# Expert blocks with gate and up weights stationary, weights copied per block by VectorE, result writes on SyncE's queue

## The edit

Gate and up use the weights as the stationary operand and the turned rows as the moving one, in four products of 128 columns, so that the result comes out with the hidden unit on the partition, and VectorE's product writes `hT` directly; the transpose of the product (`hh`) and its copy are gone. The stationary operand is read from one of three fixed buffers `wgu` (in `CW`, unused at that time), to which VectorE copies an expert's gate and up weights (128x512 float32) up to three blocks ahead, with the expert's number in a register. ScalarE copies the down product to `yb` in place of VectorE, and SyncE's queue writes it to `YG`, between the transfers of `Xm`. Banks are renumbered, the pipeline is one turn shorter, and two of the shared expert's residual additions, the mask steps and the spread of the slots move.

```diff
+            for m in range(NB):                                    # SyncE
+                sp.wait_ge(s.y_sb, m + 1)
+                sp.dma_start(YG[m * 128:(m + 1) * 128, :], yb[:, m % 4, :]).then_inc(yg_out[m % 4], 16)
+                if m < 16:
+                    c = m // 4
+                    if m % 4 == 0:
+                        sp.wait_ge(s.sh_res, c + 1)
+                    for j in range(2 * (m % 4), 2 * (m % 4) + 2):
+                        dst = Xm.rearrange("b (h j) d -> j b h d", j=HD0)[j]
+                        sp.dma_start(dst[:, 4 * c:4 * c + 4, :], X[j * B:(j + 1) * B, 4 * c:4 * c + 4, :]).then_inc(s.xm_out, 16)
+                if m == 20:
+                    sp.wait_ge(s.xm_out, 4 * HD0 * 16)
+                if m >= 20 and m % 3 == 2 and (m - 20) // 3 < 8:
+                    c = (m - 20) // 3
+                    sp.dma_start(X[:, 2 * c:2 * c + 2, :], Xm[2 * c:2 * c + 2].rearrange("b s d -> s b d")).then_inc(s.xin, 16)
...
-                m = n - 4                                          # ScalarE
+                m = n - 2
                 if m >= 0:
-                    act.wait_ge(s.y_sb, m + 1)
-                    act.dma_start(YG[m * 128:(m + 1) * 128, :], yb[:, m % 4, :]).then_inc(yg_out[m % 4], 16)
+                    act.wait_ge(s.y_blk, m + 1)
+                    if m >= 4:
+                        act.wait_ge(yg_out[m % 4], 16 * (m // 4))
+                    nc.scalar.activation(yb[:, m % 4, :], bank(Y_BANKS[m % 2])[:, 0:D], ACT.Copy).then_inc(s.y_sb, 1)
...
-                    for k in range(DK):                            # TensorE
-                        ins = mm(bank(2 + m % 2)[:, 0:2 * I], xgT[:, m % 2, k, :], WGU[:, k, bass.ds(e, 1), :].rearrange("p e c -> p (e c)"),
-                                 start=(k == 0), stop=(k == DK - 1))
+                    pe.wait_ge(s.picked_w, m + 1)
+                    for z in range(2):
+                        for k in range(DK):
+                            ins = mm(bank(GU_BANKS[m % 2])[:, z * I:(z + 1) * I], wgu[m % 3][:, k, z * I:(z + 1) * I],
+                                     xgT[:, m % 2, k, :], start=(k == 0), stop=(k == DK - 1))
...
-                    tr(bank(4 + m % 2)[:, 0:I], hh[:, m % 2, :], ident).then_inc(s.h_xp, 1)
...
+            def pick(n):                                           # VectorE
+
+                e = dve.value_load(eid[0:1, n:n + 1], min_val=0, max_val=E - 1)
+                if n >= 3:
+                    dve.wait_ge(s.gu_ready, n - 2)
+                nc.vector.tensor_copy(wgu[n % 3], WGU[:, :, bass.ds(e, 1), :].rearrange("p k e c -> p k (e c)")).then_inc(s.picked_w, 1)
...
+            for n in range(NB):
+                dve.wait_ge(s.silu, n + 1)
+                if n >= 2:
+                    dve.wait_ge(s.y_blk, n - 1)
+                tt(hT[:, n % 2, :], sg[:, n % 2, :], bank(GU_BANKS[n % 2])[:, I:2 * I], ALU.mult).then_inc(s.h_ready, 1)
+                if n == 1:
+                    shared_residual(3)
+                if n + 3 < NB:
+                    pick(n + 3)
+                if 5 <= n < 29 and n % 2:
+                    mask((n - 5) // 2 // 3, (n - 5) // 2 % 3)
```

More of the change, by code:

```diff
@@ L28 @@
 EARLY = 10
+GU_BANKS, Y_BANKS = (2, 5), (3, 4)
 UP_BANKS = ((0, 1), (3, 4))
@@ L137, in flamingo_kernel @@
         sg = XNf[:, 1536:1792].rearrange("p (u d) -> p u d", u=2)
-        hh = XNf[:, 1792:2048].rearrange("p (u d) -> p u d", u=2)
         hT = XNf[:, 2048:2304].rearrange("p (u d) -> p u d", u=2)
@@ L147, in flamingo_kernel @@
         picked = CWf[:, 1024:1536].rearrange("p (v t e) -> p v t e", v=2, t=NT)
+        wgu = [CWf[:, lo:lo + 512].rearrange("p (k c) -> p k c", k=DK) for lo in (0, 512, 1536)]
         blk1 = RT[:, 1024:1024 + 16 * NB].bitcast(bf16).rearrange("p (v t n) -> p v t n", v=2, t=NT)
@@ L310, in flamingo_kernel @@
         s.slots = sem("slots")
-        s.h_T = sem("h_T")
-        s.h_xp = sem("h_xp")
+        s.picked_w = sem("picked_w")
         s.slotsB = sem("slotsB")
@@ L425, in _ @@
                 sp.dma_start(dst, src.rearrange("(h p) c -> p h c", p=128)).then_inc(s.ab_w, 16)
[L427 to L437, removed]
+            for m in range(NB):
[13 more added lines that the diff above has]
+                    sp.dma_start(X[:, 2 * c:2 * c + 2, :], Xm[2 * c:2 * c + 2].rearrange("b s d -> s b d")).then_inc(s.xin, 16)
             for a in range(2):
@@ L520, in _ @@
                 shared_parts(g)
-            for n in range(NB + 4):
+            for n in range(NB + 2):
                 if n < NB:
@@ L533, in _ @@
                         act.wait_ge(s.h_ready, m - 1)
-                    nc.scalar.activation(sg[:, m % 2, :], bank(2 + m % 2)[:, 0:I], ACT.Silu).then_inc(s.silu, 1)
-                m = n - 4
+                    nc.scalar.activation(sg[:, m % 2, :], bank(GU_BANKS[m % 2])[:, 0:I], ACT.Silu).then_inc(s.silu, 1)
+                m = n - 2
                 if m >= 0:
-                    act.wait_ge(s.y_sb, m + 1)
-                    act.dma_start(YG[m * 128:(m + 1) * 128, :], yb[:, m % 4, :]).then_inc(yg_out[m % 4], 16)
+                    act.wait_ge(s.y_blk, m + 1)
+                    if m >= 4:
+                        act.wait_ge(yg_out[m % 4], 16 * (m // 4))
+                    nc.scalar.activation(yb[:, m % 4, :], bank(Y_BANKS[m % 2])[:, 0:D], ACT.Copy).then_inc(s.y_sb, 1)
             def latent(g, c):
@@ L799, in spread @@
                 pe.wait_ge(s.spread, 1)
-                pe.wait_ge(s.h_ready, NB)
+                pe.wait_ge(s.sh_res, 4)
                 for v in range(4):
-                    ins = mm(bank(3)[:, v * B:(v + 1) * B], SP4[:, v, :], cf[:, C_B:C_B + B], start=True, stop=True)
+                    ins = mm(bank(6)[:, v * B:(v + 1) * B], SP4[:, v, :], cf[:, C_B:C_B + B], start=True, stop=True)
                 ins.then_inc(s.spread_ps, 1)
@@ L807, in _ @@
             experts = {}
-            for n in range(NB + 3):
+            for n in range(NB + 2):
                 if n < NB:
@@ L822, in _ @@
                 if 0 <= m < NB:
-                    e = pe.value_load(eid[0:1, m:m + 1], min_val=0, max_val=E - 1)
-                    experts[m] = e
+                    experts[m] = pe.value_load(eid[0:1, m:m + 1], min_val=0, max_val=E - 1)
+                    pe.wait_ge(s.picked_w, m + 1)
                     pe.wait_ge(s.xg_T, m + 1)
@@ L835, in _ @@
                     if m >= 2:
-                        pe.wait_ge(s.h_T, m - 1)
-                    tr(bank(4 + m % 2)[:, 0:I], hh[:, m % 2, :], ident).then_inc(s.h_xp, 1)
[L838 to L843, removed]
                         pe.wait_ge(s.y_sb, m - 1)
-                    mm(bank(6 + m % 2)[:, 0:D], hT[:, m % 2, :], WD[:, bass.ds(experts.pop(m), 1), :].rearrange("p e d -> p (e d)"),
+                    mm(bank(Y_BANKS[m % 2])[:, 0:D], hT[:, m % 2, :], WD[:, bass.ds(experts.pop(m), 1), :].rearrange("p e d -> p (e d)"),
                        start=True, stop=True).then_inc(s.y_blk, 1)
@@ L977, in _ @@
             for c in range(2):
-                if c:
+                if c == 0:
+                    pe.wait_ge(s.y_sb, NB)
+                else:
                     pe.wait_ge(s.kr_w, 1)
@@ L987, in _ @@
                 ins.then_inc(s.ab_ready, 1)
-            pe.wait_ge(s.y_sb, NB)
+            pe.wait_ge(s.slotsB, 1)
             for c in range(4):
@@ L1478, in _ @@
             dve.wait_ge(s.slots, 1)
-            for g in range(1, 4):
-                shared_residual(g)
+            def pick(n):
[3 more added lines that the diff above has]
+                nc.vector.tensor_copy(wgu[n % 3], WGU[:, :, bass.ds(e, 1), :].rearrange("p k e c -> p k (e c)")).then_inc(s.picked_w, 1)
+            dve.wait_ge(s.moe_w, 5 * 16)
+            shared_residual(1)
+            pick(0)
+            pick(1)
+            shared_residual(2)
+            pick(2)
             def mask(c, step):
@@ L1641, in _ @@
             dve.wait_ge(s.spread_ps, 1)
-            nc.vector.tensor_copy(slotB[:, :, :], bank(3)[:, 0:2 * B].rearrange("p (v b) -> p v b", v=2))
-            nc.vector.tensor_copy(wcB[:, :, :], bank(3)[:, 2 * B:4 * B].rearrange("p (v b) -> p v b", v=2)).then_inc(s.slotsB, 1)
+            nc.vector.tensor_copy(slotB[:, :, :], bank(6)[:, 0:2 * B].rearrange("p (v b) -> p v b", v=2))
+            nc.vector.tensor_copy(wcB[:, :, :], bank(6)[:, 2 * B:4 * B].rearrange("p (v b) -> p v b", v=2)).then_inc(s.slotsB, 1)
             dve.wait_ge(s.slotsB, 1)
```

## The program it belongs to

```python
probs = softmax(xt @ Wr.T + bias)              # 2048 tokens, 16 experts
topk_val, topk_idx = top_k(probs, 2)
w = topk_val / (sum(topk_val) + 1e-9)
g = einsum('th,ehi->tei', xt, Wg)              # h = 256, i = 128
u = einsum('th,ehi->tei', xt, Wu)
y = einsum('tei,eih->teh', silu(g) * u, Wd)
routed = einsum('tke,tk,teh->th', one_hot(topk_idx), w, y)
shared = silu(xt @ sWg) * (xt @ sWu) @ sWd
return routed + shared
```

## The kernel as it stood

| | us |
|---|---|
| median of three runs | 592.73 |
| profiled execution, its time / its span | 593.39 / 591.5 |
| TensorE busy over the span | 543.8 (92%) |
| in 180 to 240 us: TensorE / VectorE / ScalarE / GpSimd busy, of 60 | 58.35 / 33.13 / 25.10 / 27.23 |
| granted TensorE clock in that stretch | 1.00 |
| a block's VectorE work: product 0.29, copy to `hT` 0.28, copy to `yb` 0.41 | |
| a block's ScalarE work: copy to `xgT` 0.38, silu 0.28 | |
| GpSimd's issue of one gather (L1226) | 0.94 |
| gather's issue to landing over the stage, min/median/max (from the readers of `Xn`) | 1.7/3.7/7.5 |
| VectorE, 128x1536 float32 from SBUF to SBUF (L1593), one | 1.012 |
| the same line, 128x1364, mean of two | 1.929 |
| mask steps on VectorE (L1486, L1489, L1491), each | 0.68, 0.68, 0.42 |

### Its profile

How to read it: one execution, slowest core, us unless ns; L and a number is a source line. 1 busy time by engine, 2 the same in 40 slices (tenths; PEclk the granted TensorE clock), 3 DMA queues, 4 the chain that set the end, 5 groups by cost and what they waited for, 6 DMA issues and landing times.

```text
span 591.5 us, 11191 instructions
## 1 busy us (share of the span) xinstructions
PE 543.8 (92%) x3726; PEld 409.8 (69%) x3726; DVE 445.3 (75%) x1061; ACT 298.0 (50%) x901; POOL 254.6 (43%) x343
## 2 busy tenths in 40 slices
PE   1899899969999989789999999899999999999996
PEld 0677678647888865457677877678777888875554
DVE  4889997896664546799689899998678764457764
ACT  2711212512344426447779755677765775435542
POOL 3767882176555506523147536684444331000000
PEclk9999999989999999989999999999999999999999
DMA  7992001727777664501011000010000000000011
GB/s 229 355 309 80 30 25 46 180 97 207 203 213 210 157 120 140 167 1 49 1 30 36 10 1 11 28 37 1 1 1 2 1 1 2 1 1 19 27 37 63
DMA packets 41775, 46.26 MB, mean 78 GB/s; under 512 B 13038, under 2 KB 34872, under 8 KB 41720
## 3 DMA queue, kind: packets, MB, share of 16 engines
q1 hardware_dynamic: 30744, 28.50, 16.0%
q0 software_dynamic: 3792, 10.36, 7.5%
q10 hardware_dynamic: 7184, 6.69, 3.4%
HBM read 33.06 MB, written 12.48 MB: 77 GB/s over the span
## 4 chain that ended last, share of the span: by engine, by line
PE 72%; DVE 16%; ACT 5%; issue 3%; DMA 3%; DVEq 0%; ACTq 0%
PE PS L954 8%; PE PS L829 7%; PE PS L686 6%; PE PS L1033 5%; PE PS L934 4%; PE PS L925 4%; PE PS L945 4%; PE PS L889 4%; PE PS L908 3%; PE PS L891 3%; PE PS L845 3%; PE PS L1047 3%; PE PS L705 2%; DVE WE L1545 2%; DVE AR L1454 2%
## 5 line engine op out<-in xcount | busy, mean ns | idle before, releaser
L608 ACT ACTIVATE WE<-PS,R 128x128 f32<-128x128 f32 x256 | 89.9, 377 | 74.9 <-DVE R L1664 74.7
L1262 POOL TENSOR_TENSOR WE<-WE 64x512 f32<-64x512 f32 x22 | 37.1, 1688 | 77.1 <-PE PS L925 58.7
L686 PE MATMUL PS<-AR 128*128 128x336 f32 (+1 forms) x192 | 52.7, 427 | 17.8 <-DMA AR<-Z 13.2
L1226 POOL DMA_INDIRECT XN<-Xn,tok x47 | 44.7, 951 | 35.4 <-PE PS L814 29.8
L686 PEld LDWEIGHTS PS<-AR 128*128 128x128 f32 x192 | 36.9, 199 | 29.6 <-issue 20.3
L608 ACT ACTIVATION_READ_ACCUMULATOR WE<-PS,R 128x1 f32 x256 | 55.3, 216 | 0.0
L1177 POOL TENSOR_TENSOR AR<-CT 128x224 f32<-128x224 f32 (+6 forms) x105 | 46.7, 481 | 12.9 <-PE PS L686 12.9
L829 PE MATMUL PS<-WE,XN 128*128 x188 | 49.9, 388 | 1.9 <-ACT XN L527 1.5
L925 PEld LDWEIGHTS PS<-AR,WE 128*128 128x128 f32 x352 | 46.3, 192 | 2.1 <-issue 0.7
L1664 DVE TENSOR_REDUCE R<-PS 128x4 f32<-128x512 f32 x64 | 41.1, 683 | 8.4 <-PE PS L908 7.6
L925 PE MATMUL PS<-AR,WE 128*128 128x128 f32 x352 | 46.4, 275 | 0.0
(11 more groups left out here) (220 smaller groups left out, 1288.5 us busy)
## 6 DMA issues: line engine op xcount, KB each, us to landing
YG<-XN ACTq DMA_DIRECT2D x47, 128.0 KB, 3.4
X<-in_x SPq DMA_DIRECT2D x4, 512.0 KB, 5.9
AR<-Z SPq DMA_DIRECT2D x4, 512.0 KB, 8.9
WE<-in_Wd SPq DMA_DIRECT2D x1, 2048.0 KB, 13.9
Xn<-XN SPq DMA_DIRECT2D x16, 128.0 KB, 1.7
AR<-in_Wo SPq DMA_DIRECT2D x1, 2048.0 KB, 10.6
Xm<-X SPq DMA_DIRECT2D x32, 64.0 KB
X<-Xm SPq DMA_DIRECT2D x8, 256.0 KB, 3.8
```

The costliest lines, as they stand in the source:

```text
L608: ins = nc.scalar.activation(P[:, u % 2, i, :], bank(a)[:, b * 128:(b + 1) * 128], ACT.Exp, bias=nm[:, u % 2, i:i + 1], accum_out=rs[:, u ...
L686: ins = mm(dst, T[:, h, (lo - k) * 128:(lo - k + 1) * 128], kv[:, h % 2, k, n0:n0 + n], start=(k == 0), stop=(k == lo))
L1226: pool.indirect_dma_start(out=xg[:, n % 4, :], out_offset=None, in_=Xn, in_offset=bass.IndirectOffsetOnAxis(ap=tok[:, n:n + 1], axis=0)).t ...
```

## A guess before measuring

TensorE's own sequence was taken to bound the expert stage. 592.7 us, less 4.2 for shorter turns and 1 for the drain, plus 1 for late gathers and writes, gave 588.5 us, range 585 to 594.

## Measured

The edit saved 0.51% of the run time.

The changed kernel takes 0.9949 of the time of the kernel before (95% interval 0.9926 to 0.9971). The medians are 591.64 us against 595.28 us, 20 runs each; the kernel before was at 592.73 us when it was timed first, so times of different sittings are not set against each other here, only ratios. The ratio is a gain of 3.0 us on 592.7 (1.7 to 4.4); the two medians alone give 0.9939, inside the interval.

A forecast was written before the change was run, and what follows sets the result against it.

The forecast's parts named there:

- shorter turns: Expert stage: a block on TensorE falls from 1.63 to 1.54 us, 0.09 us less, or 4.2 us over 47.
- a shorter drain: End of the expert stage: shorter by the transpose, its copy and their handovers, about 1 us.
- late gathers and writes: Expert stage: late gathers, and result writes behind row reloads on one queue, cost about 1 us together.
- The direction: Whole kernel: faster by over 0.2% chance 0.70, within 0.2% 0.13, slower 0.17.
- the bound: Expert stage: TensorE bounds it, four pieces a block with no wait between them, 1.63 us in sum.
- a gather of 5.1 us fits: Late in the expert stage: 5.1 us landing plus about 0.65 us, 5.75 us, must fit four blocks, 6.2 us then.
- Weights stationary: Gate and up products: eight 128-column instructions at 0.11 us take 0.89 us, against 0.87 for four of 256.
- The turns and the drain together: Expert stage: 4.2 us saved over 47 blocks, and about 1 us in the drain.
- VectorE and ScalarE: Expert stage: VectorE's copy 0.35 us, or nearer 0.7, under 1.54 us a block; ScalarE some 1.1 us; neither ends last.
- The way to a slower kernel: VectorE's copy and GpSimd's descriptor writing collide: copy over 1 us, 1.75 us a block, about 598 us; slower chance 0.17.
- The write queue: Expert stage: result writes behind row reloads on one queue, with late gathers, cost about 1 us together.

## Looking back

### Why the prediction came out as it did

The prediction was that the kernel takes 588.5 us where it took 592.7, from 4.2 us for shorter turns and about 1 us for a shorter drain, less about 1 us for late gathers and writes. The change gained 3.0 us (ratio 0.9949, interval 0.9926 to 0.9971). The plain difference of the measured 591.6 us and the 592.7 us of the first timing is only 1.1 us, but the same old kernel had a median of 595.3 us beside the new one, so the ratio is the measure used here. The direction and the bound held; the term for late gathers was too small, 1 us where it was 2.4, and the reckoning behind it, that a gather of 5.1 us fits, was wrong for the last blocks.

**What bounds the stage.** The prediction took TensorE's own sequence, with no wait in it, as the bound. That held until the gathers of the unfilled blocks came late. A turn, which is TensorE's work on one block, fell from 1.63 to 1.54 us. The main cause of the measured gain is the transpose that TensorE no longer does in each of 47 turns: with a transpose of 0.11 us a turn put back and everything else of the change kept, the turn was 1.65 us and the kernel took 1.0004 (0.9976 to 1.0031) of the time before.

**Weights stationary.** Eight 128-column instructions with their own weights were to take 0.89 us, by the attention scores of the same shape, against 0.87 for four of 256 columns. They took 0.89 us. The Trainium skill's page "TensorE: Matmul & The Clock Gate", section "LDWEIGHTS (loading the stationary operand)", puts a weight load at P/1.2 ns for P columns, an estimate of 107 ns for 128; the pace in the trace agrees, with eight loads and their products in 0.89 us, 0.11 us each, while a single load there takes longer by itself (138 to 144 ns, ahead of the transposes of a block). The loads ran beside the products, and the swap cost 0.02 us a turn, not more.

**The turns and the drain together** were to save 5.2 us. Where no gather was late, with different rows read for the unfilled blocks in both kernels, the stage was 81.6 us before the change and 76.5 us after it, 5.1 us less: 4.3 up to the last block's transposes and 0.8 behind them. The sum was right there, as far as one profile of each kernel tells: from block 1 to block 41, ahead of the blocks whose rows were made different, two profiles of the old kernel differ by 0.9 us.

**VectorE and ScalarE.** VectorE's copy was put at 0.35 us, or near 0.7 when GpSimd contends; it took 0.45 us on average, and about 0.5 us more went by before it, where the program loads the expert's number into a register. ScalarE's new copy took 0.38 us. TensorE's weight loads waited for VectorE's copy once, 0.3 us, in 142 to 200 us. The way to a slower kernel, a copy of over 1 us that sets 1.75 us a turn, did not come about.

**The write queue.** All result writes now go through SyncE's queue, behind the row reloads, and ScalarE never waited for a write to land. The Trainium skill, "Trainium Kernel Development and Optimization", section "Key Constraints", says that transfers issued from SyncE, ScalarE and GpSimd all run on the same 16 DMA engines, and that issuing from several of them saves issue time alone; no run here moves the writes alone, and the trace agrees as far as it goes, as with different rows for the unfilled blocks the turns stayed at 1.54 to 1.59 us to the end with all writes on that one queue.

**The step that failed** is "late gathers, and result writes behind the row reloads on one queue, should cost about 1 us together". It held a median landing of 5.1 us plus 0.65 us to the issue against the 6.2 us that four blocks would take, and found room, although the longest landing over the stage was 7.5 us. That median mixed two kinds. Blocks 41 to 46 hold no token of this input, and each of their gathers reads row 0 of the source 128 times. The gathers in 203 to 213 us, which read that row, took 6.8 us to land in the kernel before, and 2.9 us when the rows were made different. The five turns from block 41 to 46 lost 1.7 us to them before the change (9.89 us against 8.16 with different rows) and 4.1 us after it (11.87 against 7.77). The difference, 2.4 us, is what the change paid for late gathers where about 1 us was forecast; the stage became 2.8 us shorter.

That one-row gathers are needed for the loss is shown, as with different rows it was gone in both kernels, in the changed one with the row reloads going on beside them. Why the change made it larger is shown less well, by one profile of each kernel. With the transpose put back, so that a turn is 1.65 us again and the late reloads stay, the five turns lost 2.0 us; with turns of 1.54 us and the reloads moved out of the way they lost 2.1 us; with short turns and late reloads together, 4.1 us. By these the faster turns alone, or the late reloads alone, add 0.3 to 0.4 us to the 1.7, and both together 2.4. In the timed ratio moving the reloads made no difference (0.9954 against 0.9949), so how the 2.4 us is shared stays open.

### What to carry to other kernels

When a shortened engine runs behind a stream of prefetches, check the slack of the slowest of them and not the median: here the gathers of the last six of 47 blocks took about twice as long, and gave back nearly half of the gain in the stage. Padding that points every index of a gather at the same row was not free here; spread the unused indices over different rows. Its price can hide in the timed result: in the old kernel spreading them shortened the stage by 1.6 us and left the ratio at 0.9997 (0.9966 to 1.0028). And where an engine's sequence has no waits in the chain, the distance from start to start of an instruction of the same shape elsewhere in the trace can price a swap of operands, as it did here (0.89 us read, 0.89 us measured).

### What the runs showed that was not expected

A packet of a gather that reads one row 128 times held its DMA engine for 0.48 us, one that reads different rows for 0.14 us (212 packets at 63.7% of 16 engines over 10 us, against 277 at 24.2%, in the changed kernel; in the kernel before it was 0.49 against 0.20 us). Result writes issued in the same 10 us of the kernel before landed after 6.3 us, and after 2.5 us with different rows. What in the memory or the engines causes it no run here shows.

The rest of the program is not still. The profiled executions took 593.39 us before and 593.26 us after the change, though the stage was 2.8 us shorter: it began 1.7 us later and the rest behind it took 1.0 us longer. The time from the first product after the stage to the end, where no edit acts, differed by 2.5 us between single profiles, and moved in step with the granted clock of TensorE in 222 to 260 us. These are the rows of that stretch (us, busy us and instructions of TensorE, its weight loads, VectorE, ScalarE and GpSimd, granted clock, DMA share, GB/s), of the changed kernel

```profile
222.00:260.00 38.00, 33.29 (x199) 18.19 (x200) 28.15 (x58) 16.09 (x39) 19.93 (x23) 0.91 0.38 114
```

and of the changed kernel with the row reloads issued earlier

```profile
222.00:260.00 38.00, 31.71 (x236) 19.36 (x235) 31.45 (x68) 17.78 (x52) 18.96 (x24) 1.00 0.29 90
```

With 1.00 the rest took 369.1 us; with 0.96 it took 369.8 and 369.9 us (the kernel before, and the changed one with different rows); with 0.91 it took 370.8, 371.3 and 371.6 us (the changed kernel, the kernel before with different rows, and the changed kernel with the transpose put back). The means below 1 mix the two levels, 2.4 and 1.2 GHz. TensorE had been busy for all but 0.2 us of 142 to 200 in the changed kernel, and has its first longer waits for other engines in the stretch shown; but it was nearly as busy in the run that kept 1.00 (57.5 of 58 us), and what decides between them no run here shows. The start of the stage moved too, from 137.70 to 142.80 us, before anything that the edits touch, and again with the granted clock: 0.98 in the first 130 us where it began by 138.5 us (four runs), 0.97 where it began at 140.2 (the changed kernel), 0.96 where it began at 142.8 (the changed kernel with different rows). Changes of 1 to 2 us are read from the stage for that reason, and the timed ratios of the two runs with different rows are weak beside their traces.
